# Six stacked bfloat16 parts in two attentions: each part on every sixth partition instead of on 16 neighbouring ones

**Profile.** How to read it: one execution, slowest core, us unless ns; L and a number is a source line. 1 busy time by engine, 2 the same in 40 slices (tenths; PEclk the granted TensorE clock), 3 DMA queues, 4 the chain that set the end, 5 groups by cost and what they waited for, 6 DMA issues and landing times. The chain is left out here.

```text
span 4695.2 us, 79035 instructions
## 1 busy us (share of the span) xinstructions
PE 3704.8 (79%) x30462; PEld 2339.3 (50%) x30462; DVE 2982.4 (64%) x5420; ACT 1911.2 (41%) x3750; POOL 1303.1 (28%) x1271
## 2 busy tenths in 40 slices
PE   5999999749999999999599989974755775666454
PEld 3544444337787777887344444433422443444433
DVE  4799999955555555554467666662255665999712
ACT  3655555514444444444155555541222443222211
POOL 2344444445555555554100000002221000000022
PEclk8999999969999999999789998876876887888677
DMA  3555555544444344442655655513256441111123
GB/s 99 182 171 194 179 171 187 173 140 121 125 126 134 121 132 127 125 130 78 129 96 93 101 100 96 98 33 132 88 115 123 56 56 61 56 56 56 54 83 95
DMA packets 465898, 527.51 MB, mean 112 GB/s; under 512 B 290424, under 2 KB 380416, under 8 KB 444288
## 3 DMA queue, kind: packets, MB, share of 16 engines
q1 hardware_dynamic: 459392, 505.79, 41.0%
q0 software_dynamic: 6144, 16.79, 1.1%
HBM read 339.85 MB, written 187.31 MB: 112 GB/s over the span
## 5 line engine op out<-in xcount | busy, mean ns | idle before, releaser
L2251 ACT ACTIVATE xat_ex<-xat_SC 128x1024 f32<-128x1024 f32 (+1 forms) x416 | 425.6, 1023 | 440.7 <-PE xat_SC L2162 425.2
L1043 DVE SCALAR_TENSOR_TENSOR gdn_f_cv<-gdn_f_PJ,gdn_f_cw,gdn_f_cv 128x510 f32<-128x510 f32 (+2 forms) x768 | 523.9, 737 | 69.3 <-ACT gdn_f_cv L995 69.0
L931 PE MATMUL gdn_f_PJ<-gdn_f_wq,gdn_xnT 128*64 128x256 f32 x4096 | 486.0, 385 | 55.5 <-DVE gdn_f_cv L1043 34.2
L931 PEld LDWEIGHTS gdn_f_PJ<-gdn_f_wq,gdn_xnT 128*64 128x64 f32 x4096 | 277.6, 137 | 309.1 <-DVE gdn_f_cv L1043 101.5
L2311 DVE TENSOR_SCALAR xat_ex<-xat_ex,xat_high 128x1024 f32<-128x1024 f32 (+1 forms) x416 | 308.3, 750 | 192.6 <-ACT xat_ex L2251 190.2
L2162 PE MATMUL xat_SC<-xat_qst,xat_kst 96*128 96x256 bf16 (+1 forms) x1664 | 271.4, 289 | 67.4 <-DMA xat_kst<-xat_k_parts 67.1
L995 ACT ACTIVATE gdn_f_cv<-gdn_f_PJ,gdn_f_cw 128x512 f32<-128x512 f32 x256 | 175.5, 685 | 331.5 <-PE gdn_f_PJ L931 331.5
L2183 PE MATMUL xat_PV<-xat_ex,xat_vv 128*17 128x256 f32 (+1 forms) x3328 | 278.0, 408 | 24.8 <-DVE xat_ex L2311 24.7
L2162 PEld LDWEIGHTS xat_SC<-xat_qst,xat_kst 96*128 96x128 bf16 (+1 forms) x1664 | 150.1, 103 | 239.2 <-issue 131.3
L942 PE MATMUL gdn_f_ZB<-gdn_f_wz,gdn_xnT 128*128 128x512 f32 x512 | 254.0, 619 | 0.0
L1470 PE MATMUL gdn_m_bank<-gdn_m_wo,gdn_m_ogT 128*128 128x256 f32 x1024 | 251.9, 390 | 0.7 <-ACT gdn_m_ogT L1577 0.7
(11 more groups left out here) (366 smaller groups left out, 8397.4 us busy)
## 6 DMA issues: line engine op xcount, KB each, us to landing
gdn_kqv_d<-gdn_f_kqv SPq DMA_DIRECT2D x64, 1024.0 KB, 7.0
gdn_m_kqv<-gdn_kqv_d SPq DMA_DIRECT2D x64, 1024.0 KB, 5.2
xat_kst<-xat_k_parts SPq DMA_DIRECT2D x144, 256.0 KB, 9.2
gdn_sz_d<-gdn_f_sz SPq DMA_DIRECT2D x64, 512.0 KB, 3.6
gdn_m_gcb<-gdn_gc_rows SPq DMA_DIRECT2D x128, 256.0 KB, 4.2
gdn_m_sz<-gdn_sz_d SPq DMA_DIRECT2D x64, 512.0 KB, 3.3
xat_k_parts<-xat_parts SPq DMA_DIRECT2D x24, 768.0 KB, 3.6
gdn_f_wq<-in_gdn_wq SPq DMA_DIRECT2D x8, 1536.0 KB, 7.2
```

What stands on the lines that cost most here:

```text
L931: mm = pe.matmul(PJ[q % NPJ][64 * m:64 * m + 64, k, :], xnT[:, kt, t0:t0 + 64], wq[:, g % 2, kt, which, m * T:(m + 1) * T], start=(kt == 0 ...
L1043: ins_ = dve.scalar_tensor_tensor(out=cv[:, q % NPJ, :, s:T], in0=PJ[q % NPJ][:, :, 0:T - s], scalar=cw[:, g, e, j:j + 1], in1=cv[:, q % N ...
L2251: act.activation(ex[0:r, g % NE_, :, :], SC[g % 2][0:r, :, :], ACT.Exp, scale=0.25).then_inc(exped, 1)
```

**Old kernel.**

| what | value |
|---|---|
| median of three runs | 4694.04 us (4693.45 to 4702.98) |
| profiled execution, its own time | 4696.95 us |
| span of the profiled execution | 4695.2 us |
| PE matmul, busy | 3704.8 us, 79% of the span |
| VectorE (DVE), busy | 2982.4 us, 64% |
| ScalarE (ACT), busy | 1911.2 us, 41% |
| GpSimd (POOL), busy | 1303.1 us, 28% |
| DMA, whole span | 527.51 MB, mean 112 GB/s |
| mean granted TensorE clock | 0.888 |

**Reference program.**

```
# layer 0, cross attention (after a layernorm of x)
scores = einsum('bhsd,bhtd->bhst', q, k) / 4
scores = clip(scores, -50, 50); scores = where(attend, scores, -10000); scores = clip(scores, -50, 50)
probs = softmax(scores); probs = probs / (probs.sum(-1) + 1e-8)
delta = layernorm(rs * (einsum('bhst,bhtd->bhsd', probs, v) @ Wo.T + bo)) * gamma + beta
x = x + delta

# layer 1, self attention (after a layernorm of x)
attn1 = softmax(einsum('bhqd,bhkd->bhqk', q1, k1) / 4)
attn2 = softmax(einsum('bhqd,bhkd->bhqk', q2, k2) / 4)
x = x + einsum('bhqk,bhkd->bhqd', attn1 - lam * attn2, v) @ o_w.T
```

**Modification.** The k-th part of a stack goes to partitions k, k + 6, k + 12, ... instead of to partitions 16k to 16k + 15. Queries and keys are laid out in the same way, so each matmul still adds the same 96 products, in another order. The source, the bytes, the number of DMAs and the order in which they are issued stay as they were.

```diff
                     for a, part in enumerate(Q_PARTS):
-                        sp.dma_start(qst[a * HD:(a + 1) * HD, s, :, :],
+                        sp.dma_start(qst[a:STACK:len(Q_PARTS), s, :, :],
                                      q_parts[part, b // 2, :, b % 2 * T:(b % 2 + 1) * T].rearrange("(d h) t -> d h t", d=HD)
                                      ).then_inc(q_loaded[s], 16)
...
                         for a, part in enumerate(K_PARTS):
-                            sp.dma_start(kst[a * HD:(a + 1) * HD, s, NH * k0:NH * (k0 + w)],
+                            sp.dma_start(kst[a:STACK:len(K_PARTS), s, NH * k0:NH * (k0 + w)],
                                          k_parts[n][part].rearrange("(d h) k -> d (h k)", d=HD)
                                          ).then_inc(st_loaded[s], 16)
...
         def load_pair(sp, st, p):
             for m in range(4):
                 for k, part in enumerate(K_PARTS if m % 2 else Q_PARTS):
-                    sp.dma_start(st[k * HD:(k + 1) * HD, m, :, :, :].rearrange("d h b t -> d (h b t)"),
+                    sp.dma_start(st[k:STACK:len(K_PARTS), m, :, :, :].rearrange("d h b t -> d (h b t)"),
                                  parts[m][part, p, :, :].rearrange("(d h) t -> d (h t)", d=HD)
                                  ).then_inc(st_loaded[p % 2][m // 2], 16)
```

**Estimate beforehand.** Prediction: where the change acts, the kernel waits for stack loads; savings of 45, 17, 26 and 45 us sum to 133 us, less a few given back, giving 4565 us, 8 times in 10 between 4530 and 4630.

**Effect.** Run time went down by 2.8%.

The kernel with the change takes 4563.09 us (median of four runs, 4560.68 to 4568.19), the kernel before beside it 4694.86 us. The ratio is 0.9717, with a 95% interval of 0.97 to 0.9734: 2.8% faster, 132 us.

The account below looks back on a forecast made before the run.

Parts of the forecast that it names:

- the projections: Self attention: the 43.9 us wait is for stores standing behind the first pair of stack loads; 26 us come off.
- Faster loads: Stack loads spread over 96 partitions at least twice as fast: a pair about 26 us instead of 52.
- its rival: Each DMA engine held by its own long row, 7.5 GB/s; time stays 4694 us or some 4700; the same 0.08.
- The gain is in two stages: Savings forecast in cross attention (45 and 17 us) and self attention (26 and 45 us), 133 us in sum.
- The later batches of the cross attention: Seven batches after batch 0 wait 51.0 us; each key chunk loaded 6.5 us earlier takes off about 45 us.
- Batch 0 of the cross attention: Waits of 16.1 and 13.5 us for a chain of stores and loads in one order; 17 us come off.
- The main part of the self attention: Four waits, 47.5 us, for rows of maxima behind a pair of stack loads; nearly all goes, 45 us.
- the few us given back for VectorE and TensorE: A few us taken off the 133 us sum, because VectorE and TensorE then bound the freed stretches.

**Why the time fell, and where the prediction was right and wrong.**

**The main cause.** The stacks are loaded nearly twice as fast, since the 16 rows of one DMA no longer meet on the same few groups of partitions of on-chip memory, and TensorE had been waiting for these loads with nothing else to do. In the middle of a load, with all engines idle, the rate rose from 120 to 220 GB/s, with the DMA engines busy all the time in both kernels; TensorE's four kinds of waits behind them (stacks of the cross attention, stores in the projections, rows of maxima, context of batch 0) fell from 172.0 us (67.1 + 43.9 + 47.5 + 13.5) to 55.0 (29.7 + 20.3 + 5.0, the last kind being gone). The time fell by 132 us, from 4694.86 to 4563.09 us.

**Faster loads: right, at a little under the rate forecast.** The prediction read the two numbers side by side, DMA engines wholly busy at 120 GB/s against 247 GB/s for a load that goes to all 128 partitions, and took it that the engines were held up where they write. It forecast at least twice the rate; in the idle middle of a load it became 1.8 times (120 to 220 GB/s), in the second pair of the self attention 1.9 times (130 to 243 GB/s). The rows, their lengths, the number of DMAs and the order stayed, so its rival, that each engine is held by its own long row into one partition (then 4694 us), is refuted by the change itself.

**What about the partitions counts.** Call partitions p with the same (p // 4) mod 8 in the same half of the 128 a group. The prediction named the Trainium skill, "SBUF — State Buffer", section "Door 1: The DMA port swizzle", by which the partitions of such a group share one of 16 ports. The rates below agree with that grouping; the ports themselves show in no run. The change alone doesn't show such groups, since it also spreads the rows and parts the neighbours. Four kernels that differ in the partitions alone do (a part is the 16 rows that one DMA writes):

| partitions of a part | rows in its fullest group | rate, idle middle of the first pair | rate, 17 us of the second pair |
|---|---|---|---|
| 16 neighbours (before) | 4 | 120 GB/s | 130 GB/s |
| every third in 48 | 3 for three parts, 2 for three | 187 GB/s | 185 GB/s |
| every second in 32 | 2 | 216 GB/s | 216 GB/s |
| every sixth in 96 (after) | 2 | 220 GB/s | 243 GB/s |

The last column is read 5 us behind the first issue of the second pair of the self attention, in the order of the table (the last figure of a line is the rate, the one before it the DMA share):

```profile
3569.30:3586.30 17.00, 7.75 (x27) 1.95 (x28) 15.66 (x16) 0.00 (x0) 7.85 (x1) 0.50 1.05 130
3527.00:3544.00 17.00, 7.85 (x27) 1.99 (x28) 15.66 (x16) 0.00 (x0) 7.75 (x1) 0.50 0.99 185
3512.00:3529.00 17.00, 7.65 (x26) 1.86 (x26) 15.73 (x15) 0.00 (x0) 7.95 (x1) 0.50 1.01 216
3495.00:3512.00 17.00, 7.64 (x26) 1.87 (x26) 15.74 (x15) 0.00 (x0) 7.96 (x1) 0.50 1.03 243
```

The rate goes in the main by the fullest group, not by the reach: every second partition reaches 31 of the 96 and is nearly as fast as every sixth; every third reaches 46 and is slower than both (4616.17 us against 4573.08 and 4563.09). Nor does it go by the number of groups reached: a part on every third partition reaches 8 or 12 of them, one on every second 8. Both conditions of a group are needed. If p and p + 32 were not in one group, no part on every third partition would have more than 2 rows in a group, and the rate should be that of every second; if the two halves of the 128 were not apart, all six parts would have 3, and the rate would not swing. It did, with every third partition, from 135 GB/s over 4 us to 216 over the next 6 and 131 over the 4 behind them.

What the fullest group leaves unsaid is why every sixth partition is up to 12% faster than every second (243 against 216 GB/s) at 2 rows for both; a part on every sixth reaches 13 or 14 groups and has 2 rows in two or three of them only, but no run tests this. Whether 216 to 243 GB/s is the pace of two rows in a group or some other ceiling stays open too: a layout with one row in each group was not tried.

**The gain is in two stages, and adds up: right.** With the self attention's stacks alone moved, the kernel became 80 us faster, with the cross attention's alone 54 us; together 134, against 132 for both, which is closer than the spread between executions allows to claim.

**The later batches of the cross attention: mis-sized.** The prediction took 45 of the 51.0 us of waits of the seven later batches, the 6.5 us by which a chunk's load would be shorter coming off each. The waits fell by 31.1 us, to 19.9, and the stretch by 36.2 us. SyncE's own queue shows what was left out, at the end of a batch, before:

```profile
2520.23 2.62 SPq L2103 DMA_DIRECT2D xat_kst<-xat_k_parts  x6
2526.78 0.38 SPq L2099 DMA_DIRECT2D xat_k_parts<-xat_parts  x1
2536.26 2.62 SPq L2103 DMA_DIRECT2D xat_kst<-xat_k_parts  x6
```

and after (start, duration, what was issued):

```profile
2500.38 3.67 SPq L2103 DMA_DIRECT2D xat_kst<-xat_k_parts  x6
2506.94 0.36 SPq L2099 DMA_DIRECT2D xat_k_parts<-xat_parts  x1
2511.37 3.64 SPq L2103 DMA_DIRECT2D xat_kst<-xat_k_parts  x6
```

From the store of the last chunk to the issue of its loads 9.48 us became 4.43 us: the store waits less behind the loads ahead of it, but still has to land and be seen, which took 3.59 us before, too, for a chunk with no loads ahead of its store (from 2414.10 to 2417.69 us). And the six small loads take 3.64 us to issue instead of 2.62. So 4.0 us came off in this batch (5.05 - 1.02), not 6.5; the mean of the seven is 4.4 (31.1 / 7). What is left of the chain of a store, its wait and six issues doesn't shrink with the rate; 2.8 us of waits stay in each batch (19.9 / 7).

**Batch 0 of the cross attention and the projections: right in kind, a little less.** 17 us were forecast for batch 0 and 13.8 came: the waits fell by 19.8 us (16.1 + 13.5 - 9.8), but the granted clock of this stretch (a mix of full speed, 2.4 GHz, and half, 1.2 GHz) went from 0.73 to 0.65 and TensorE's own work in it from 25.1 to 28.1 us. 26 us were forecast for the projections and 23.6 came: at 220 GB/s the 6.3 MB of a pair take 28.6 us, not 26.

**The main part of the self attention: mis-sized the other way.** 45 us were forecast, the four waits for the rows of maxima that stand behind a pair. They fell by 42.5 us (47.5 to 5.0), but the two stretches of the main part became 54.5 us shorter (11.8 + 42.7). The prediction had left out the second kind of wait in the same place, 7.7 us for the pair itself, which is gone, and the clock: TensorE's work from the first scores on fell from 240.0 to 233.5 us, with the granted clock at 0.97 instead of 0.90.

So the 4565 us forecast for a measured 4563 owe some of their closeness to luck: two errors of opposite sign, 9 us too much in the later batches of the cross attention and 9 us too little in the main part of the self attention, nearly cancel, and the few us given back for VectorE and TensorE are about what batch 0 and the projections fell short (3.2 and 2.4 us).

**What to carry to other kernels.**

When DMA engines are busy all the time at a rate far below that of another load of the same kernel, look at which partitions one DMA writes: a DMA of few long rows should not put them on neighbouring partitions, and the partitions should be chosen so that the fullest group gets few rows, which is not the same as spreading them far (every third partition was slower than every second). Where both operands of a contraction are laid out alike, the rows of a stack may be moved freely at no cost for the matmul (the score matmul of the cross attention takes 273 ns at the median before and after). And a load is worth speeding up only where an engine ends its idle time on it, or on a small transfer queued behind it. Here two of the waits named VectorE and the rows of maxima, and the large loads ahead of them were the cause: with the self attention's loads alone made faster, these two fell from 43.9 to 19.6 us and from 47.5 to 4.8 us.

**What the runs showed of the hardware that was not expected.**

A DMA onto every sixth partition takes SyncE longer to issue than one onto 16 neighbours, with the same bytes and rows: 589 ns at the median against 420 ns in the self attention's pairs. With the change in the self attention alone, both medians stand in one trace: 589 ns there, and 420 ns in the cross attention, where the stacks lie as before.

```profile
L2103 SPq DMA_DIRECT2D xat_kst<-xat_k_parts x192: 302/420/2141, 2285.0 to 3052.0; - x192
```

```profile
L2438 SPq DMA_DIRECT2D att_st<-att_q_parts x48: 485/589/597, 3474.8 to 3709.3; - x48
```

(issue time in ns, minimum, median and maximum, in the kernel with the self attention's stacks alone moved). With the stacks on every second and on every third partition the median is 589 ns too, so it goes with there being a gap and not with its width.

The busy share of the DMA engines doesn't tell whether they are at their best: it was 1.00 at 120 GB/s and 0.98 at 220 GB/s.
